# Graph attention: leaky ReLU on ScalarE into PSUM, mask on GpSimd, ELU regrouped, one power for two norms, one negation a batch

**Profile.** How to read it: one execution, slowest core, us unless ns; L and a number is a source line. 1 busy time by engine, 2 the same in 40 slices (tenths; PEclk the granted TensorE clock), 3 DMA queues, 4 the chain that set the end, 5 groups by cost and what they waited for, 6 DMA issues and landing times.

```text
span 1413.7 us, 22423 instructions
## 1 busy us (share of the span) xinstructions
PE 1180.1 (83%) x7590; PEld 618.2 (44%) x7590; DVE 1059.3 (75%) x2713; ACT 659.1 (47%) x1265; POOL 731.7 (52%) x643
## 2 busy tenths in 40 slices
PE   2676667754998999999999999999999999999952
PEld 2444434422444444444445454444445444444421
DVE  5889998834466877878788887878788787878732
ACT  2656655621344545445444544545454544544421
POOL 3566666550223554645546555644656465555653
PEclk8988898865799999999999999999999999999975
DMA  4322222014665647354555645365654735465100
GB/s 134 112 75 75 75 74 68 1 29 71 83 87 72 84 69 99 62 84 75 82 86 85 91 75 85 62 84 85 90 85 74 100 61 84 76 87 73 32 8 7
DMA packets 76833, 103.94 MB, mean 74 GB/s; under 512 B 8496, under 2 KB 35536, under 8 KB 76720
## 3 DMA queue, kind: packets, MB, share of 16 engines
q1 hardware_dynamic: 76720, 102.51, 43.0%
HBM read 21.36 MB, written 4.19 MB: 18 GB/s over the span
## 4 chain that ended last, share of the span: by engine, by line
PE 37%; DMA 22%; DVE 8%; issue 4%; SPq 3%; POOL 2%; ACT 1%; POOLq 0%; ACTq 0%; DVEq 0%
DMA QS<-q 16%; PE b_p L1148 10%; PE b_p L1165 6%; PE b_out L1185 6%; DMA QS<-mrow 6%; PE b_sum L1198 4%; SPq L766 3%; PE b_tail L1136 2%; PE b_p L1168 2%; PE b_tail L1282 1%; DVE q L985 1%; DVE minus_max L875 1%; PE b_tail L1256 1%; PE b_sum L1247 1%; PE b_prep L1233 1%
## 5 line engine op out<-in xcount | busy, mean ns | idle before, releaser
L861 DVE CUSTOM_DVE_ANT_0 b_p<-b_p,causal 128x512 f32<-128x512 f32 (+1 forms) x512 | 316.0, 633 | 142.4 <-PE b_p L1148 141.0
L811 POOL TENSOR_TENSOR s_prob<-s_prob,s_prob_j 128x512 f32<-128x512 f32 x192 | 255.4, 1348 | 275.1 <-PE b_out L1185 259.6
L1148 PE MATMUL b_p<-KS,QS 96*128 96x512 f32 (+3 forms) x1024 | 340.4, 389 | 37.8 <-DMA QS<-q 35.3
L1126 ACT ACTIVATE s_prob_j<-b_p 128x512 f32<-128x512 f32 x384 | 222.2, 596 | 208.9 <-PE b_p L1165 154.4
L1165 PE MATMUL b_p<-QS,KS 98*128 98x512 f32 x640 | 284.8, 446 | 20.4 <-DMA QS<-mrow 19.5
L1148 PEld LDWEIGHTS b_p<-KS,QS 96*128 96x128 f32 x1024 | 177.1, 195 | 272.3 <-DVE s_row_max L861 90.8
L1126 ACT ACTIVATE s_prob<-b_p 128x512 f32<-128x512 f32 x256 | 152.7, 596 | 255.5 <-PE b_p L1165 167.6
L866 DVE TENSOR_REDUCE s_row_max<-b_p 128x2 f32<-128x512 f32 (+1 forms) x192 | 132.1, 688 | 66.6 <-PE b_p L1153 65.4
L1165 PEld LDWEIGHTS b_p<-QS,KS 98*128 98x128 f32 x640 | 126.6, 198 | 38.4 <-issue 24.9
L544 PE MATMUL b_hp<-probT,hs 128*128 128x512 f32 x128 | 75.4, 698 | 66.2 <-DVE probT L350 66.2
L1185 PE MATMUL b_out<-s_prob_j,V 128*32 128x384 f32 (+2 forms) x1536 | 124.1, 396 | 0.5 <-ACT s_prob_j L1126 0.4
(11 more groups left out here) (161 smaller groups left out, 2018.8 us busy)
## 6 DMA issues: line engine op xcount, KB each, us to landing
QS<-q SPq DMA_DIRECT2D x192, 256.0 KB, 5.6
adj<-in_adj SPq DMA_DIRECT2D x16, 1024.0 KB, 5.4
KS<-s SPq DMA_DIRECT2D x48, 256.0 KB, 7.6
live<-live SPq DMA_DIRECT2D x64, 128.0 KB, 4.5
x_all<-in_x SPq DMA_DIRECT2D x16, 256.0 KB, 5.7
sxT<-sxT_all SPq DMA_DIRECT2D x16, 256.0 KB, 6.0
out<-fo SPq DMA_DIRECT2D x16, 256.0 KB, 5.7
QS<-mrow SPq DMA_DIRECT2D x64, 16.0 KB
```

The costliest lines, as they stand in the source:

```text
L811: nc.gpsimd.tensor_tensor(to, to, prob_j[:, v - T], ALU.add).then_inc(S["added"], 1)
L861: nc.vector.tensor_tensor_reduce(out=src, in0=src, in1=k["causal"][:, N - width:N], scale=1.0, scalar=-3e38, op0=ALU.add, op1=ALU.max, acc ...
L1126: nc.scalar.activation(prob(h, v).rearrange("p e q -> p (e q)"), b_p2[:, v % 2], ACT.Exp, scale=SCALE).then_inc(S["p2_exp"], 1)
L1148: ins = nc.tensor.matmul(bank[:, i], QS[0:KROWS, h.n, e, P * tile:P * tile + P], KS[0:KROWS, h.bt.par, h.n, 0:width], start=(i == 0), stop ...
```

**Timings so far.**

| what | before |
|---|---|
| median of the runs | 1414.12 us |
| the profiled execution: time, span | 1415.47 us, 1413.7 us |
| busy in the whole span: PE, VectorE, ScalarE, GpSimd | 1180.1, 1059.3, 659.1, 731.7 us |
| busy in 180 to 240 us: PE, VectorE, ScalarE, GpSimd | 42.80, 53.37, 36.78, 37.96 us of 60 |
| granted TensorE clock in 180 to 240 us | 0.83 |
| VectorE, ELU halves `ymin` and `y`, one of each a batch | 1.09 and 1.06 us on average |
| ScalarE, addition of the source term into `z`, four a batch | 0.69 us on average |
| ScalarE, table loads in the graph phase | one, 1.28 us |

**Reference program.**

```python
h = jnp.einsum('bnf,fo->bno', x, W)                # x: normalised input
e_src = jnp.einsum('bno,o->bn', h, a_src)
e_dst = jnp.einsum('bno,o->bn', h, a_dst)
e = e_src[:, :, None] + e_dst[:, None, :]
e = jnp.where(e > 0, e, 0.2 * e)                   # leaky ReLU
e = jnp.where(adj > 0, e, -9e15)                   # adj: int32, 512 x 512 a graph
attention = jax.nn.softmax(e, axis=-1)
return jax.nn.elu(jnp.einsum('bnm,bmo->bno', attention, h))
...
x = x + gnn(layernorm(x), adj)
x = x + ffn(layernorm(x))
```

**Modification.**

- ScalarE adds the source term and applies the leaky ReLU in one Prelu activation that writes to PSUM, into the two halves of `b_h` in turn; VectorE's leaky ReLU and the tile `z` go. The score reads PSUM.
- The mask is made by GpSimd, into two buffers in turn.
- ELU plus residual is min(exp(y), 1) - 1 plus (max(y, 0) + x), in place of exp(min(y, 0)) plus (max(y, 0) - 1), plus x. GpSimd adds once instead of twice.
- The variances of the two norms go through one addition and one power.
- One negation covers the four row maxima, and the exponentials wait for it.
- ScalarE and VectorE copy two transposed tiles each (three and one before), and the order of ScalarE's and VectorE's work within a pass is new.

```diff
+            def mask(s):
+                pool.wait_ge(adj_in[s.par], (s.half + 1) * 16)
+                wait(pool, S["score"], (s.num - 1) * T)
+                nc.gpsimd.tensor_scalar(masked[:, s.par], adj[:, s.par], 0, NEG_INF,
+                                        ALU.is_le, ALU.mult).then_inc(S["mask"], 1)
...
-                if a.real():
-                    power(var_eps, rstd, S["var"], S["rstd"], a)
-                if c.real():
-                    power(var_eps2, rstd2, S["var2"], S["rstd2"], c)
+                if s.real():
+                    mask(s)
+                if a.real() or c.real():
+                    power(bt, a.real(), c.real())
...
-                    nc.gpsimd.tensor_tensor(y[:], y[:], yexp[:], ALU.add).then_inc(S["ysum"], 1)
...
-                    nc.gpsimd.tensor_tensor(x1, y[:], x1, ALU.add).then_inc(S["x1"], 1)
+                    nc.gpsimd.tensor_tensor(x1, y[:], yexp[:], ALU.add).then_inc(S["x1"], 1)
...
-                nc.vector.scalar_tensor_tensor(out=z[:, i], in0=z[:, i], scalar=ALPHA, in1=z[:, i],
-                                               op0=ALU.mult, op1=ALU.max).then_inc(S["leak"], 1)
...
-                nc.vector.tensor_tensor_reduce(out=e[:, i], in0=z[:, i], in1=masked[:, i], scale=1.0,
+                nc.vector.tensor_tensor_reduce(out=e[:, i], in0=leaked(i), in1=masked[:, s.par, i], scale=1.0,
...
-            def negate(s, i):
-                dve.wait_ge(S["score"], s.num * T + i + 1)
-                nc.vector.tensor_scalar(neg_max[:, i:i + 1], row_max[:, i:i + 1], -1.0, None,
-                                        ALU.mult).then_inc(S["nmax"], 1)
+            def negate(s):
+                dve.wait_ge(S["score"], (s.num + 1) * T)
+                nc.vector.tensor_scalar(neg_max[:], row_max[:], -1.0, None, ALU.mult).then_inc(S["nmax"], 1)
...
-                    nc.vector.tensor_scalar(masked[:], adj[:, s.par], 0, NEG_INF,
-                                            ALU.is_le, ALU.mult).then_inc(S["mask"], 1)
...
                 if s.real():
-                    leak(s, 0)
+                    score(s, 0)
+                    score(s, 1)
+                if g.real():
+                    turn_copy(g, 2)
                 if r.real():
-                    dve.wait_ge(S["yscaled"], r.num + 1)
-                    nc.vector.tensor_scalar(ymin[:], y[:], 0.0, None, ALU.min).then_inc(S["aggr"], 1)
-                    dve.wait_ge(S["aggr"], r.num + 1)
-                    nc.vector.tensor_scalar(y[:], y[:], 0.0, -1.0, ALU.max, ALU.add).then_inc(S["ymax"], 1)
+                    dve.wait_ge(S["yexp"], r.num + 1)
+                    nc.vector.tensor_scalar(yexp[:], yexp[:], 1.0, -1.0, ALU.min, ALU.add).then_inc(S["ylow"], 1)
+                    nc.vector.scalar_tensor_tensor(out=y[:], in0=y[:], scalar=0.0, in1=tiles(r),
+                                                   op0=ALU.max, op1=ALU.add).then_inc(S["yhigh"], 1)
                 if s.real():
-                    score(s, 0)
...
                     score(s, 2)
                 if g.real():
                     turn_copy(g, 3)
                 if s.real():
...
                     score(s, 3)
-                if s.real():
-                    negate(s, 3)
+                    negate(s)
...
             def add_src(s, i):
 
-                wait(act, S["score"], (s.num - 1) * T + i + 1)
-                nc.scalar.activation(z[:, i], b_ed[:], ACT.Identity, bias=hs[:, s.par, i, F:F + 1]).then_inc(S["z"], 1)
+                if i >= 2:
+                    act.wait_ge(S["score"], s.num * T + i - 1)
+                nc.scalar.activation(leaked(i), b_ed[:], ACT.Prelu, bias=hs[:, s.par, i, F:F + 1],
+                                     alpha=ALPHA).then_inc(S["z"], 1)
...
-                    for i in range(T - 1):
-                        add_src(s, i)
+                    add_src(s, 0)
+                    add_src(s, 1)
                 if g.real():
                     turn_copy(g, 0)
-                if s.real():
-                    add_src(s, T - 1)
+                if r.real():
+                    act.wait_ge(S["yscaled"], r.num + 1)
+                    wait(act, S["x1"], r.num)
+                    nc.scalar.activation(yexp[:], y[:], ACT.Exp).then_inc(S["yexp"], 1)
                 if g.real():
                     turn_copy(g, 1)
-                    turn_copy(g, 2)
-                if r.real():
-                    act.wait_ge(S["aggr"], r.num + 1)
-                    wait(act, S["ysum"], r.num)
-                    nc.scalar.activation(yexp[:], ymin[:], ACT.Exp).then_inc(S["yexp"], 1)
+                if s.real():
+                    add_src(s, 2)
+                    add_src(s, 3)
...
+                    act.wait_ge(S["nmax"], s.num + 1)
                     for i in range(T):
-                        act.wait_ge(S["nmax"], s.num * T + i + 1)
...
                     pe.wait_ge(S["xnT"], s.num + 1)
-                    wait(pe, S["hs"], s.num)
+                    wait(pe, S["score"], s.num * T)
```

More of the change, by code:

```diff
@@ L157, in phase_gnn @@
     stats = sb("stats", [P, T, 6])
-    mv = sb("mv", [P, T, 2])
-    var_eps = sb("var_eps", [P, T])
-    rstd = sb("rstd", [P, T])
+    moments = sb("moments", [P, 2, T, 2])
+    var_eps = sb("var_eps", [P, 2, T])
+    rstd = sb("rstd", [P, 2, T])
     xn = sb("xn", [P, T, F])
@@ L163, in phase_gnn @@
     hs = sb("hs", [P, 2, T, F + 1])
-    masked = sb("masked", [P, T, N])
-    z = sb("z", [P, T, N])
+    masked = sb("masked", [P, 2, T, N])
     e = sb("e", [P, T, N])
@@ L174, in phase_gnn @@
     y = sb("y", [P, T, F])
-    ymin = sb("ymin", [P, T, F])
     yexp = sb("yexp", [P, T, F])
     stats2 = sb("stats2", [P, T, 6])
-    mv2 = sb("mv2", [P, T, 2])
-    var_eps2 = sb("var_eps2", [P, T])
-    rstd2 = sb("rstd2", [P, T])
     xn2 = sb("xn2", [P, T, F])
@@ L209, in phase_gnn, with leaked, both @@
     S = {n: sem("g_" + n) for n in (
-        "stat", "var", "rstd", "xc", "xn", "xT", "xnT", "h", "ed", "hs", "z", "mask", "leak", "score", "nmax",
-        "prob", "pT", "probT_a", "probT_v", "hp", "hpT", "hn", "rinv", "yscaled", "aggr", "yexp", "ymax", "ysum", "x1",
-        "stat2", "var2", "rstd2", "xc2", "xn2", "x2T", "xn2T", "sx", "sxkeep")}
+        "stat", "var", "rstd", "xc", "xn", "xT", "xnT", "h", "ed", "hs", "z", "mask", "score", "nmax",
+        "prob", "pT", "probT_a", "probT_v", "hp", "hpT", "hn", "rinv", "yscaled", "yexp", "ylow", "yhigh", "x1",
+        "stat2", "xc2", "xn2", "x2T", "xn2T", "sx", "sxkeep")}
+    COPIES = T // 2
+    def leaked(i):
+        return b_h[:, 2 * (i % 2):2 * (i % 2) + 2].rearrange("p a c -> p (a c)")
+    def both(tile, a, c):
+        return tile[:, 0 if a else 1:2 if c else 1]
     FIRST, LAST = 0, B + 5
@@ L270, in _, with power @@
                 nc.gpsimd.memset(k["ones_n"][:, n, n:n + 1], 1.0).then_inc(p_const, 1)
[L272 to L276, removed]
+            def power(bt, a, c):
+                pool.wait_ge(S["var"], bt.num + 1)
+                nc.gpsimd.tensor_tensor(both(rstd, a, c), both(var_eps, a, c),
+                                        k["neg_half"][:, 0:T * (a + c)].rearrange("p (k t) -> p k t", t=T),
+                                        ALU.pow).then_inc(S["rstd"], 1)
@@ L277, in norm_apply @@
+            def norm_apply(bt, it, slot, out, chain_sem, out_sem):
                 x = k["x1_all"][:, bt.num].rearrange("p (t f) -> p t f", t=T)
-                nc.gpsimd.tensor_tensor(out[:], x, bcast(m[:, :, 0], 2, F), ALU.subtract).then_inc(chain_sem, 1)
-                pool.wait_ge(rstd_sem, bt.num + 1)
+                nc.gpsimd.tensor_tensor(out[:], x, bcast(moments[:, slot, :, 0], 2, F), ALU.subtract).then_inc(chain_sem, 1)
+                pool.wait_ge(S["rstd"], it.num + 1)
                 pool.wait_ge(chain_sem, bt.num + 1)
-                nc.gpsimd.tensor_tensor(out[:], out[:], bcast(rs[:], 2, F), ALU.mult).then_inc(out_sem, 1)
@@ L283, in body @@
-            def body(bt):
-                a, r, c = bt, bt.shift(-3), bt.shift(-4)
-                if a.real():
-                    power(var_eps, rstd, S["var"], S["rstd"], a)
-                if c.real():
-                    power(var_eps2, rstd2, S["var2"], S["rstd2"], c)
+                nc.gpsimd.tensor_tensor(out[:], out[:], bcast(rstd[:, slot], 2, F), ALU.mult).then_inc(out_sem, 1)
+            def mask(s):
[3 more added lines that the diff above has]
+                                        ALU.is_le, ALU.mult).then_inc(S["mask"], 1)
@@ L289, in body @@
+            def body(bt):
+                a, s, r, c = bt, bt.shift(-1), bt.shift(-3), bt.shift(-4)
+                if s.real():
+                    mask(s)
+                if a.real() or c.real():
+                    power(bt, a.real(), c.real())
                 if a.real():
                     wait(pool, S["xT"], a.num)
-                    norm_apply(a, mv, rstd, xn, S["rstd"], S["xc"], S["xn"])
+                    norm_apply(a, bt, 0, xn, S["xc"], S["xn"])
```

(72 more changed lines are left out.)

**After the run.** Run time went up by 2.8%.

| | before | after |
|---|---|---|
| median of four runs each | 1414.36 us | 1456.48 us (1455.79 to 1458.29) |
| ratio, 95% interval | | 1.0283 [1.0261, 1.0305] |
| the profiled execution: time, span | 1415.47, 1413.7 us | 1458.29, 1456.5 us |
| busy in 180 to 240 us: PE, VectorE, ScalarE, GpSimd | 42.80, 53.37, 36.78, 37.96 us | 31.79, 38.52, 26.95, 42.34 us |
| granted TensorE clock in 180 to 240 us | 0.83 | 0.74 |

What follows compares the result with a forecast made beforehand. VectorE was taken to bound the graph stage at 17.4 us a batch; a new chain of about 15.2 us would save 2.2 us in each of 16 batches, 35 us, from 1414 to about 1379 us, range 1356 to 1402.

Steps and rivals of the forecast that it cites:

- VectorE bounds the graph stage: Graph stage, steady stretch: VectorE works almost without a gap through a batch of 17.4 us, so it sets the pace.
- VectorE loses some 6 us a batch: VectorE, per batch: leaky ReLUs and mask 5.3 us off, small operations 0.6, scores about 1; a 0.7 us copy added.
- The scores get near 0.75 us with one operand in PSUM: Scores on VectorE: from 0.69 us undisturbed and 1.63 beside GpSimd to near 0.75, about 1 us less a batch.
- A new chain through one negation and four exponentials takes about 15.2 us a batch: From one xnT copy to the next, exponentials starting after the last score and negation: 2.2 us less a batch.
- GpSimd has room, the mask is at most 4.7 us: GpSimd, per batch: mask at most four 512-element passes, about 4.7 us; a 1.53 us power and 1.63 us addition go.
- Prelu and Exp may not share a table: Strongest way to slower: four 1.28 us table loads a batch on ScalarE's chain, 82 us more, about 1460; slower 0.09.

**Why the prediction was wrong.**

Forecast were 1379 us, 1356 to 1402; measured were 1456.48 us, 2.8% slower than before.

**The main cause.** VectorE's merged negation of the row maxima (128x4, SBUF to SBUF) comes 0.34 us after GpSimd has started its mask, and it is held until the mask ends: it lasts 6.76 us in a steady batch, where it takes 0.17 us with no GpSimd instruction beside it. The four exponentials, and through them the next batch, wait for it. A batch went from 17.48 us to 20.49. With the negation in four pieces of 128x1 at the same point, and nothing else altered, the kernel took 1383.91 us; with it on ScalarE 1375.52; with the mask back on VectorE 1373.00. Between one negation of 128x4 and four of 128x1 at the same point of the program lie 73 us.

The Trainium skill, "SBUF — State Buffer", section "Who interferes with whom", states the rule: GpSimd and VectorE share one pair of SBUF ports; a VectorE instruction in a two-port mode contends for it, as does one with two SBUF inputs against a GpSimd instruction that reads SBUF; and whichever issues first has it for the whole instruction while the other fully blocks. For the mask as one instruction the trace agrees: the negation ended at 209.67 us and the mask at 209.66. For the mask in four parts it does not: a negation begun 0.36 us into a part of 1.92 us took 0.28 us, so the part did not block VectorE for its whole length. The Trainium skill, "Vector Engine (DVE) Microarchitecture Reference", section 5.1, lets a `tensor_scalar` from SBUF to SBUF into the two-port mode where its most major dimension of more than one element is even, or odd and of the same size in source and destination. That fits 128x4 and 128x8 being held. A 128x1 operand has no such dimension, and that this keeps it out is an inference; no run here shows the modes or the ports themselves.

**Step by step.**

- "VectorE bounds the graph stage": it was busy for 53.37 of 60 us of the steady stretch before, which bears it out. "VectorE loses some 6 us a batch": the work fell by more. Before, a batch cost VectorE 15.5 us (53.37 us of 60 at 17.48 us a batch); with the mask back on VectorE and nothing holding the negation, 9.0 us (37.27 us of 60 at 14.41), its mask of 1.23 us included. In the changed kernel the 38.52 us of 60 still count the held 6.76 us of each batch as busy.
- "The scores get near 0.75 us with one operand in PSUM": right, 0.68 us.
- "A new chain through one negation and four exponentials takes about 15.2 us a batch" (its terms add up to 15.3): near, where nothing holds the negation. With the mask back on VectorE a batch took 14.41 us and the kernel 1373 us. But the chain had no term for the negation itself, which took 6.76 us of it in the changed kernel.
- "GpSimd has room, the mask is at most 4.7 us": this step failed, twice. The size was off: four passes of 1.18 us were no upper bound, and the mask took 7.09 us. Little room was left: with the negation on ScalarE GpSimd was busy for 58.08 of 60 us, so the 14.89 us of that batch are GpSimd's limit rather than the chain's, and that they lie near the forecast is luck. Above all the forecast put what the mask does to VectorE at nothing. The forecast had read that a score took 1.63 us beside GpSimd instead of 0.69, used it as a price that would fall, and did not ask which of the new instructions would stand beside the longest GpSimd instruction of the phase. The merge of the negations made that worse unseen: before, the four of 128x1 took 0.145 us on average, some of them with GpSimd at work beside them.
- "Prelu and Exp may not share a table": it did not happen; there is one table load of 1.28 us in the phase before and after. The slower outcome came by a way that was not named, and that the measured 1456 us lies near the 1460 us given for this one is chance.

The rival that the merged negation costs the time by putting all exponentials behind the last score is refuted by the runs with the negation on ScalarE and in four pieces at the same point: there too the exponentials come behind the last score, and the kernel is 2.4 to 2.8% faster than before.

Left open: why parts of 1.92 us held VectorE for only some of their length, and why the mask takes 7.09 us on GpSimd, 3.46 ns an element, where two-input passes of 512 elements take 1.04 us or 2.03 ns an element; neither its integer input nor its two operations was tried alone.

**What to carry to other kernels.**

Work moved to GpSimd can be paid for twice: in GpSimd's time, and in a VectorE instruction that starts while it runs and is of a form that gets held (here a `tensor_scalar` of 128x4 or 128x8 from SBUF to SBUF), for up to the rest of one GpSimd instruction. So ask of each VectorE instruction on the critical path which GpSimd instruction will be under way when it starts, and keep GpSimd's instructions short (the mask in four parts took 69 us off, in one run) or that instruction in a form that was not held here (an operand in PSUM, one element a partition, another engine). Where a tiny instruction has a mean of microseconds and no named releaser, suspect a hold: look for another engine's row that ends at the same moment.

**What the runs showed of the hardware.**

- A 128x4 `tensor_scalar` on VectorE took 0.17 us alone and up to 6.77 beside a 7.09 us GpSimd instruction; one of 128x8 up to 5.65 where it takes 0.17. Each ended 0.02 to 0.03 us after the GpSimd instruction. Not held beside the same GpSimd instruction: 128x1 (0.14 to 0.15 us), eight batch-norm statistics (1.64 us), eight aggregates (0.62 us), a product with one operand in PSUM (0.69 us), and ScalarE's exponentials (0.71 us) and copies (0.58 us).
- Beside the same work in parts of 1.92 us these two were held at a part's start (until 0.63 us into it) and at its end (begun 1.34 us in or later), and not when begun 0.58 to 1.27 us in.
- The hold goes both ways: GpSimd's power of 128x8 took 1.66 us, and 2.59 us where it began 0.14 us after VectorE's mask of 1.23 us.
- A `scalar_tensor_tensor` with two SBUF inputs took 0.68 us alone and 1.53 us beside GpSimd's 512-element passes, as in the run with the negation on ScalarE.
- Merging four instructions of 0.146 us into one changed the shape of the instruction, and the merged one was held where the four were not: 73 us between two kernels that differ in nothing else.
- The mask of 128x2048 int32 took 7.09 us on GpSimd and 1.23 us on VectorE, 5.8 times as long; cut in four it took 1.92 us a part.
